# Attention stage of a decoder layer: where the inverse sums are applied, how a score tile is masked, how many key tiles are turned by DMA

## The edit

Eight key tiles of a unit are turned by DMA and five by TensorE. A score tile is masked by two instructions of two PSUM banks each, each with its own wait and signal, and their two row minima are joined. The result of a unit is stored without its inverse sums; the output stage loads the sums beside each tile of the result, and GpSimd multiplies the two before the split. The load of the sums in the attention stage goes, and their store stays.

```diff
-    ND = 7
+    ND = 8
     NP = NT - ND
     DW = ND * P
-    P_AT = (0, 1, 2, 5, 8, 11)
-    P_TILES = (7, 8, 9, 12, 10, 11)
+    P_AT = (0, 1, 2, 5, 8)
+    P_TILES = (8, 9, 10, 12, 11)
     TAIL_AT = P_TILES.index(NT - 1)
     D_AT = [pos for pos in range(NT) if pos not in P_AT]
     AT = {0: 1, 3: 2, 6: 3, 9: 0}
-    TURN_AT = {2: 3, 5: 4, 8: 5, 10: 0, 11: 1, 12: 2}
-    assert NP * BODY % RING == 0 and NP * BODY % TB == 0 and KP == NT * P and len(P_AT) == NP
+    TURN_AT = {2: 3, 5: 4, 10: 0, 11: 1, 12: 2}
+    EXP_AT = {2: 1, 5: 2, 8: 3}
+    FREES_BANK = (NP - TB, NP - TB, NP, TB, TB)
+    assert NP * BODY % RING == 0 and NP == 5 and TB == 3 and KP == NT * P and len(P_AT) == NP
...
-    o_sb = chip.at("o_sb", [P, 2, QW], 51456)
-    inv_b = chip.at("inv_b", [P, QW], 50560)
+    o_sb = chip.at("o_sb", [P, 2, QW], 20864)
     t_min = chip.small("t_min", [P, 2 * QT])
+    t_half = chip.small("t_half", [P, 2, 2 * QT])
...
-        def load_inverse(i, u):
-            wait_apart(sp, inv_out, inv_landed(4 * unit(i, u) + 3), sp_passed)
-            wait_apart(sp, o_done, done(unit(i, u) - 1), sp_passed)
-            sp.dma_start(inv_b[:], iS[unit(i, u)].rearrange("j q -> (j q)").partition_broadcast(P)).then_inc(inv_in, 16)
...
-            if pos == 6:
-                load_inverse(i, u)
...
-            if pos in (2, 5, 8) and after:
-                exp(act, i, u + 1, TURN_AT[pos] - 2)
+            if pos in EXP_AT and after:
+                exp(act, i, u + 1, EXP_AT[pos])
             if pos == NT - 1 and exists(i, u + 2):
                 exp(act, i, u + 2, 0)
             if pos in (2, 8) and after:
-                halves_hi_act(act, i, u + 1, TURN_AT[pos] - 2)
+                halves_hi_act(act, i, u + 1, EXP_AT[pos])
...
-        wait_apart(dve, s_done, done(tile(i, u, j)), dve_passed)
-        dve.tensor_tensor_reduce(banked(p_sb[u % 2][:, j, 0:KP]), psum[:, 0:SB, 0:SW],
-                                 banked(minus_mask[:, j % 2]), guards.score_scale, 3.4028235e38, ALU.add, ALU.min,
-                                 t_min[:, n:n + 1]).then_inc(t_done, 1)
-        wait_apart(dve, t_done, done(tile(i, u, j)), dve_passed)
-        dve.tensor_scalar(t_min[:, n:n + 1], t_min[:, n:n + 1], TOP, None, ALU.add).then_inc(bias_done, 1)
+        for h in range(2):
+            at = slice(SB // 2 * h, SB // 2 * (h + 1))
+            wait_apart(dve, s_done, half_done(tile(i, u, j), h), dve_passed)
+            dve.tensor_tensor_reduce(banked(p_sb[u % 2][:, j, 0:KP])[:, at], psum[:, at, 0:SW],
+                                     banked(minus_mask[:, j % 2])[:, at], guards.score_scale, 3.4028235e38, ALU.add,
+                                     ALU.min, t_half[:, h, n:n + 1]).then_inc(t_done, 1)
+        wait_apart(dve, t_done, half_done(tile(i, u, j), 1), dve_passed)
+        dve.tensor_scalar(t_min[:, n:n + 1], t_half[:, 0, n:n + 1], t_half[:, 1, n:n + 1], TOP, ALU.min, ALU.add
+                          ).then_inc(bias_done, 1)
...
-            dve.wait_ge(inv_in, inv_landed(unit(i, u)))
             dve.wait_ge(o_out[u % 2], landed(BODY * i + u // 2 * 2 - 1))
             wait_apart(dve, pv_done, done(pv_step(i, u, NT - 1)), dve_passed)
-            dve.scalar_tensor_tensor(o_sb[:, u % 2], o_bank(i, u), guards.v_up, inv_b[:], ALU.mult, ALU.mult
-                                     ).then_inc(o_done, 1)
+            dve.tensor_scalar(o_sb[:, u % 2], o_bank(i, u), guards.v_up, None, ALU.mult).then_inc(o_done, 1)
...
-        pe.wait_ge(t_done, done(tile(i, u, j) - 1))
         for b in range(SB):
+            if b % 2 == 0:
+                pe.wait_ge(t_done, half_done(tile(i, u, j) - 1, b // 2))
             w = slice(0, SW if b < SB - 1 else LAST)
             last = product(pe, psum[:, b, w], q_hi[slot][:, q], q_lo[slot][:, q],
                            k_hi[slot][:, b, w], k_lo[slot][:, b, w], True, True)
-        last.then_inc(s_done, 1)
+            if b % 2:
+                last.then_inc(s_done, 1)
...
-            pe.wait_ge(pT_lo_done, done(step - TB))
+            pe.wait_ge(pT_lo_done, done(step - FREES_BANK[n]))
             for j in range(QT):
-                last = pe.transpose(t_bank(m)[:, P * j:P * (j + 1)], p_sb[u % 2][:, j, P * kt:P * (kt + 1)], ident)
+                last = pe.transpose(t_bank(n)[:, P * j:P * (j + 1)], p_sb[u % 2][:, j, P * kt:P * (kt + 1)], ident)
...
+    EARLY_SCALED = {(-2, 4): 0, (-2, 8): 1, (-1, 1): 2}
+    AHEAD_O = LEAD + 2
+    IR = 2
     w_raw = raw[:, 0:WR * 2 * D].rearrange("p (r h n) -> p r h n", r=WR, h=2)
+    inv_b = chip.at("inv_b", [P, IR, W], 51072)
...
+    def load_inverse(sp, n):
+        t, c = tile(n)
+        if n >= IR:
+            sp.wait_ge(o_scaled, SCALED_BEFORE + n - IR + 1)
+        item = t // 2 * QUADS + c
+        sp.dma_start(inv_b[:, n % IR].rearrange("p (u h q) -> p u h q", u=2, h=2),
+                     iS[2 * item:2 * item + 2].rearrange("u (h t) q -> t u h q", t=2)[t % 2].partition_broadcast(P)
+                     ).then_inc(inv_in[n % IR], 16)
...
+            load_inverse(sp, n + OR)
             sp.wait_ge(o_lo_done, n + 1)
             load_o(sp, n + OR)
...
+        scale_o(pool, len(EARLY))
         for n in SLOTS:
+            if len(EARLY) < n + AHEAD_O < STEPS:
+                scale_o(pool, n + AHEAD_O)
...
+    def scale_o(pool, n):
+        pool.wait_ge(o_in[n % OR], 16 * (n // OR + 1))
+        pool.wait_ge(inv_in[n % IR], 16 * (n // IR + 2))
+        pool.tensor_tensor(o_raw[:, n % OR], o_raw[:, n % OR], inv_b[:, n % IR], ALU.mult).then_inc(o_scaled, 1)
+
     def split_hi(act, n):
         if n < JOINT:
             act.wait_ge(w_in[n % WR], 16 * (n // WR + 1))
             act.copy(w_hi[n // 2][:, n % 2 * 2:n % 2 * 2 + 2], w_raw[:, n % WR]).then_inc(w_hi_done, 1)
-        act.wait_ge(o_in[n % OR], 16 * (n // OR + 1))
+        act.wait_ge(o_scaled, SCALED_BEFORE + n + 1)
...
+        wait_attention_stored(dve, chip)
```

More of the change, by code:

```diff
@@ L2004, in attention, with t_bank @@
     low_rows = chip.small("low_rows", [P, 2])
-    def t_bank(m):
-        return psum[:, SB + m % TB, :]
+    def t_bank(n):
+        return psum[:, SB + n % TB, :]
     mask_in, k_in, q_in, v_in = (sem(name) for name in ("consts_in", "k_in", "q_in", "v_in"))
@@ L2019, in attention @@
     turned = [sem(f"pd_in{s}") for s in range(2)]
-    inv_out, inv_in = sem("x_in0"), sem("x_in1")
+    inv_out = sem("x_in0")
     pT_done, pT_lo_done = sem("pT_done"), sem("pT_lo_done")
@@ L2031, in done_down, with half_done @@
         return done(TT + n)
+    def half_done(n, h):
+        return done(2 * n + h)
     def turn_landed(n):
@@ L2397, in split_kq_hi @@
         act.wait_ge(*((k_in, landed(item)) if n < 2 else (scaled, done(item))))
-        act.wait_ge(s_done, done(QT * 2 * (item - 1) - 1))
+        act.wait_ge(s_done, half_done(QT * 2 * (item - 1) - 1, 1))
         act.copy(hi[slot], raw).then_inc(kq_hi, 1)
@@ L2442, in split_p @@
             act.wait_ge(pv_done, done(pv_before(i, u, n)))
-            act.copy(pT_hi[:, m % RING], t_bank(m)).then_inc(pT_hi_act, 1)
+            act.copy(pT_hi[:, m % RING], t_bank(n)).then_inc(pT_hi_act, 1)
             if n == TAIL_AT:
@@ L2520, in split_p @@
             r = slice(0, 96 if n == TAIL_AT else P)
-            dve.tensor_tensor(pT_lo[r, m % RING], t_bank(m)[r], pT_hi[r, m % RING], ALU.subtract).then_inc(pT_lo_done, 1)
+            dve.tensor_tensor(pT_lo[r, m % RING], t_bank(n)[r], pT_hi[r, m % RING], ALU.subtract).then_inc(pT_lo_done, 1)
         def invert(i, u):
@@ L2578, in transpose_p @@
         def transpose_p(i, u, n):
-            m, step, kt = NP * u + n, turn_step(i, u, n), P_TILES[n]
+            step, kt = turn_step(i, u, n), P_TILES[n]
             if n == 0:
@@ L2650, in wait_attention_stored, with wait_inverses_stored, output_and_experts @@
         eng.wait_ge(chip.sem(f"o_out{s}"), landed(B * H // 2 - 1))
-def output_and_experts(chip, oS, x1S, WoT, AT, routeT, BwT, out):
+def wait_inverses_stored(eng, chip, units):
+    eng.wait_ge(chip.sem("x_in0"), landed(TT + 4 * units - 1))
+def output_and_experts(chip, oS, iS, x1S, WoT, AT, routeT, BwT, out):
     sem, psum, ident, raw = chip.sem, chip.psum, chip.ident, chip.raw
@@ L2697, in output_and_experts @@
     o_in = [sem(f"o_in{s}") for s in range(OR)]
+    inv_in, o_scaled = [sem(f"kvw_in{6 + s}") for s in range(IR)], sem("kvw_hi_done")
+    SCALED_BEFORE = 8 + 2 * PRODUCTS + 2
     x1_in, expert_loaded, consts = [sem(f"x1_in{s}") for s in range(2)], sem("consts_in"), sem("ident_done")
@@ L2748, in first_loads @@
             load_o(sp, FIRST_AT[u, pos])
-        if (u, pos) == (3, 0):
+            load_inverse(sp, FIRST_AT[u, pos])
+        if (u, pos) == (3, 1):
             load_o(sp, WR)
+            load_inverse(sp, WR)
     def load_ahead(sp, n):
@@ L2758, in load_ahead @@
                 wait_attention_stored(sp, chip)
+                wait_inverses_stored(sp, chip, 2 * B * G)
+            load_inverse(sp, n + OR)
```

(4 more changed lines are left out.)

## What the kernel has to compute

```python
# x: 4 x 256 x 512, context: 4 x 1601 x 512, 32 query heads, 8 key heads of 128
x = layernorm(x + sparse_gated_ffn(x))
q, k = rmsnorm(x @ Wq.T, q_norm_w), rmsnorm(ctx @ Wk.T, k_norm_w)   # per head
v = ctx @ Wv.T
probs = softmax(q @ k.T / sqrt(128) + mask)                         # rows of 1601 keys
x = layernorm(x + (probs @ v).reshape(256, 4096) @ Wo.T)
x = layernorm(x + top1_lora_experts(x))
```

## The kernel as it stood

| what | before |
|---|---|
| time, median of 3 | 2427.79 us |
| profiled execution: its own time, its span | 2430.8 us, 2430.4 us |
| attention stage in the profile | about 930 to 2217 us |
| busy share from 1000 to 1500 us | PE 98%, DVE 78%, ACT 76%, POOL 75%, DMA engines 83% |
| granted TensorE clock from 1000 to 1500 us | 1.00 |
| chain that ended last, whole span | PE 45%, SPq 33% (line 2192 alone 20%) |
| busy share from 2300 to 2430 us (output stage) | PE 96%, DVE 44%, ACT 20%, POOL 5%, DMA engines 30% |

### Profiler output for the unedited kernel

One profiled execution on the slowest core, in us unless ns is written; L12 is line 12 of the kernel. 1 busy time (PEld: TensorE's weight loads), 2 busy tenths in 40 slices (PEclk: granted clock), 3 DMA queues, 4 the chain that ended last, 5 costly groups with the idle time before them and its releaser, 6 DMA issues.

```text
span 2430.4 us, 45071 instructions
## 1 busy us (share of the span) xinstructions
PE 2383.0 (98%) x12414; PEld 1650.8 (68%) x12414; DVE 1829.1 (75%) x2707; ACT 1593.3 (66%) x3248; POOL 1463.5 (60%) x1365
## 2 busy tenths in 40 slices
PE   9999999999999999999999999999999999999998
PEld 8878888888888886555555555555555555556887
DVE  5899999996865446777777777777777777776544
ACT  3187787787552556677777777777777777776321
POOL 0077877787640236787777777777777777763000
PEclk9999999999999999999999999999999999999999
DMA  6334433443364446888888888888888888879432
GB/s 232 119 101 120 130 106 110 130 112 112 120 211 135 150 133 199 196 177 194 186 197 182 196 183 202 193 184 197 185 198 183 198 183 200 193 145 244 149 109 65
DMA packets 749053, 398.43 MB, mean 164 GB/s; under 512 B 493265, under 2 KB 696145, under 8 KB 748977
## 3 DMA queue, kind: packets, MB, share of 16 engines
q1 hardware_dynamic: 748976, 397.52, 64.6%
HBM read 183.85 MB, written 96.11 MB: 115 GB/s over the span
## 4 chain that ended last, share of the span: by engine, by line
PE 45%; SPq 33%; issue 10%; DMA 8%; DVE 1%; POOL 1%; ACT 1%; POOLq 0%; ACTq 0%; DVEq 0%
SPq L2192 20%; PE banks L206 12%; PE banks L208 11%; PE banks L207 11%; PE banks L1137 8%; DMA inverse_sums<-p_invT 6%; SPq L2199 3%; SPq L2163 2%; SPq L2210 2%; PE banks L436 2%; SPq L2204 1%; SPq L103 1%; SPq L2140 1%; SPq L2157 1%; SPq L104 1%
## 5 line engine op out<-in xcount | busy, mean ns | idle before, releaser
L1058 DVE TENSOR_SCALAR_CACHE_REDUCE flags<-abs_s,thr 128x1376 bf16<-128x1376 f32 x256 | 403.7, 1643 | 1.1
L2521 DVE TENSOR_TENSOR pT_lo<-banks,pT_hi 128x512 f16<-128x512 f32 (+1 forms) x384 | 257.5, 684 | 157.2 <-ACT pT_hi L2443 157.2
L206 PE MATMUL banks<-k_hi,q_hi 128*128 128x416 f16 (+1 forms) x1024 | 342.9, 335 | 8.9 <-DVE t_min L2482 4.5
L207 PE MATMUL banks<-k_lo,q_hi 128*128 128x416 f16 (+1 forms) x1024 | 341.3, 333 | 0.0
L208 PE MATMUL banks<-k_hi,q_lo 128*128 128x416 f16 (+1 forms) x1024 | 341.1, 333 | 0.0
L2443 ACT CAST pT_hi<-banks 128x512 f16<-128x512 f32 x384 | 215.4, 585 | 161.9 <-PE banks L2586 160.9
L2482 DVE CUSTOM_DVE_ANT_0 p_even<-banks,minus_mask,guard_scalars 128x1664 f32<-128x1664 f32 x128 | 249.2, 1947 | 33.3 <-PE banks L208 33.2
L2482 DVE CUSTOM_DVE_ANT_0 p_odd<-banks,minus_mask,guard_scalars 128x1664 f32<-128x1664 f32 x128 | 249.4, 1948 | 30.3 <-PE banks L208 29.4
L2414 ACT ACTIVATE p_even<-p_even,t_min 128x1601 f32<-128x1601 f32 x128 | 209.3, 1635 | 3.0 <-DVE t_min L2486 2.2
L2414 ACT ACTIVATE p_odd<-p_odd,t_min 128x1601 f32<-128x1601 f32 x128 | 209.2, 1634 | 1.0 <-DVE t_min L2486 0.2
L914 ACT ACTIVATE k_sb<-banks,rstd 128x128 f32<-128x128 f32 x392 | 106.8, 384 | 114.6 <-POOL rstd L810 114.6
(11 more groups left out here) (286 smaller groups left out, 6512.3 us busy)
## 6 DMA issues: line engine op xcount, KB each, us to landing
raw<-keys SPq DMA_DIRECT2D x32, 800.5 KB, 4.5
keys<-kT_sb SPq DMA_DIRECT2D x50, 512.0 KB, 5.0
values<-v_sb SPq DMA_DIRECT2D x50, 512.0 KB, 3.6
raw<-values SPq DMA_DIRECT2D x32, 768.0 KB
queries<-qT_sb SPq DMA_DIRECT2D x64, 256.0 KB, 2.7
raw<-queries SPq DMA_DIRECT2D x32, 512.0 KB, 5.3
r_sb<-query_roots SPq DMA_DIRECT2D x32, 512.0 KB, 6.5
inv_b<-inverse_sums SPq DMA_DIRECT2D x64, 256.0 KB, 3.5
```

The costliest lines, as they stand in the source:

```text
L206: pe.matmul(out, a_hi, b_hi, start=start, stop=False)
L207: pe.matmul(out, a_hi, b_lo, start=False, stop=False)
L1058: bits.done(dve.tensor_scalar(flags[:, tt % 2], abs_s[:, tt], thr[:, tt:tt + 1].bitcast(F32), 0.0, ALU.is_lt, ALU.add, accum_out=out[:, tt ...
L2521: dve.tensor_tensor(pT_lo[r, m % RING], t_bank(m)[r], pT_hi[r, m % RING], ALU.subtract).then_inc(pT_lo_done, 1)
```

## Expected

TensorE was taken to bound attention, SyncE's queue close behind. Savings of about 1.1 us a unit (near 68 us) were cut to 0.55, 34 us in all, less about 1 us for the output stage: 2395 us, range 2370 to 2420.

## On the chip

Run time went up by 1.2%.

The kernel takes 2458.34 us after the change (median of 4 runs, 2454.86 to 2460.45) and took 2428.49 us before: a ratio of 1.0121, 95% interval 1.0109 to 1.0133. It is slower by 1.2%, and the forecast was 2395 us.

What follows compares the result with a forecast made beforehand.

Steps and rivals of the forecast that it cites:

- The output stage: Stage after attention: applying the sums there costs about 1 us, since GpSimd has room for the multiplication.
- The eighth tile: Attention stage, TensorE: four transposes of one key tile leave each unit, freeing 0.44 us of the engine.
- The sums out of the attention stage: Attention stage: TensorE's waits for the output behind the inverse sums should go, 0.17 us a unit.
- The masks in halves: Attention stage: the first two banks free earlier, so most waits of scores for the mask, 0.47 us a unit, go.
- the longer transposes: SyncE's queue in attention: eight-tile transposes each hold it 0.14 us more, 1.1 us a unit over eight issues.
- the rival built on it: Longer transposes and fuller DMA engines make SyncE's queue the limit at 19.8 us a unit; 2440 us; slower, chance 0.10.
- The prediction's sum for the queue: SyncE's queue in attention: its work estimated at 18.3 to 18.7 us a unit, level with TensorE's 18.5.
- VectorE, put at 86% busy: Attention stage: VectorE gains two masks' overheads, loses a split of 0.69 us and ends near 86% busy.
- TensorE being 98% busy: Attention stage, 1000 to 1500 us: TensorE is the bound, about 19.6 us a unit, SyncE's queue close behind.

## Review

### Why the prediction was wrong

The change made the kernel slower by 29.9 us, and the main cause is the loading and applying of the inverse sums in the output stage: it lengthened that stage from 205.3 to 242.2 us. With the sums put back into the attention stage, and the rest of the change kept, the output stage took 205.2 us again. The second cause is the eighth tile: with seven tiles turned by DMA, and the rest of the change kept, the kernel took 2437.85 us, 20.5 us less. The gain of the attention stage, 11.0 us in the profile, was too small to pay for it. Putting the sums back also gave up 24.4 us of the attention stage, so the kernel with them back, 2442.86 us, was only 15.5 us under the change. Undoing either part alone thus leaves the kernel slower than before; the masks in halves without the other two parts were not run.

**The output stage: the step that failed most.** The prediction took about 1 us for it, because GpSimd was 5% busy there and had room for a multiplication; this term measured 36.9 us. Room on the engine was the wrong question. TensorE was 97% busy in that stage (199.1 of 205 us), and the change put two things ahead of each of its 64 steps: a load of sums and a multiplication of about 1.4 us. With the loads left out (GpSimd then multiplies by old sums) the stage took 216.1 us and the kernel 2436.27, so the loads are worth 26.1 us of the stage and 22.1 us of the time. About 11 us of the stage are left; the multiplication and a wait of VectorE at the start of the stage stay in that run, and no run parted these two. With the loads the load of a result lands after 4.3 us in place of 2.7, the DMA share is 61% in place of 36% (both from 2240 to 2420 us), and normalised rows and splits come late; TensorE, which waited 0.2 us before, waits 25.4 us, and its granted clock falls to a mean of 0.95, with products at half speed for some 4 us behind the longest wait. The Trainium skill says (DMA: Bandwidth & Descriptors, Two DMAs through the same engine are not ordered) that descriptors of one queue on one engine start in order; the trace fits this in so far as a result's load, issued behind that of its sums, lands 1.6 us later with them, but the traffic alone could do that too. How much of the 26.1 us is this order and how much the traffic is open: no run parted them. A third buffer brought 3 us of the stage, less than the 5 us by which the stages of equal code differ between profiles, and nothing in the time; moving VectorE's wait at the start brought nothing; and taking the inverse roots first on GpSimd brought 11 us of the stage in one profile, in which attention ended 5 us later, but 4 us of the time, within the spread of the runs.

**The eighth tile: the sign was wrong.** The prediction counted 0.44 us of TensorE's time saved in each unit, some 27 us. TensorE did lose those transposes. But with seven tiles by DMA and the rest of the change kept, the attention stage was over 19.3 us earlier. The bound seems to have become the path of the turned tiles: conversion on ScalarE (0.94 us for seven tiles, 1.05 for eight), difference on GpSimd (1.89 and 2.13), transpose (lands after 3.0 and 3.2), then ScalarE's next conversion in the same buffer, which waits for the landing, and behind it in ScalarE's order the splits, and behind those VectorE's taking of the output. The eighth tile makes every link longer, while TensorE's own work in a unit gets 0.44 us shorter, so the path shows more. TensorE's waits for the output and the splits, 9 and 1 us in 1000 before, became 37 and 43. That the eighth tile costs the time is shown by the run; that this path is the bound is read from the waits and not shown. ScalarE's wait for landings alone does not mark it: it was 105 us in 1000 before and 112 after. Another order of turning and an earlier reuse of PSUM banks came with the tile and went with it, and were not tried apart; the waits ahead of TensorE's transposes, 8.9 us in 1000, name no engine.

**The sums out of the attention stage: right in direction, and larger than said.** The prediction gave 0.17 us a unit for TensorE's wait for the output. Measured, with eight tiles, the move saved 24.4 us of the stage, near 0.38 us a unit over 64 units. It shows in TensorE's waits, with eight tiles and the sums put back 55.2 us in 1000 for the output and 58.4 for the splits, and with the sums moved 37.4 and 42.6. But with the sums back VectorE had no wait for the sums themselves before it took the output; what their load held up is more likely SyncE's queue, which has 23% of the chain of waits then and 4% with the sums moved. That the gain came through the queue is read from the chain and not shown apart.

**The masks in halves: right where they could act.** With seven tiles TensorE's wait for the mask fell from 24.1 to 0.2 us in 1000 us. With eight it stayed at 28.9. VectorE's waits for scores, 43 us before, were gone with seven and with eight, so it came late to them in both; with eight it waited longer for ScalarE's splits, 170 us in 1000 against 121. That this held the mask up is not shown. Together with the move of the sums they brought the stage from 2225.1 to 2194.8 us. The halves were not tried alone.

**SyncE's queue: the longer transposes did not come.** The prediction's estimate of 0.14 us more for each transpose, which no row gave, and the rival built on it both missed: the issue took 1.243 us with eight tiles and 1.233 with seven. The queue's share of the chain of waits fell from 33% to 4%. The prediction's sum for the queue was unsound as well: from 19.6 us a unit its terms (1.1 more, 0.39 and 0.55 less) lead to 19.8, which is the rival's, and not to 18.3 to 18.7. VectorE, put at 86% busy, was 78 to 80% busy.

**What the busy share said.** The prediction began with TensorE being 98% busy. The Trainium skill warns of that (Perfetto Trace Analysis, Identifying the Most-Contended Engine): matmul busy time is not a good measure of how near the engine is to its limit. The trace agrees: TensorE was 98% busy before, yet with seven tiles and the other parts of the change the same stage, at 99%, was 30 us shorter. The waits in the rows were the better guide, and those for mask and output were real; what was missing was the path that would be next.

### What to carry to other kernels

Before work is moved into a stage, ask what bounds that stage and how long the way from a load to its use becomes, not whether the engine that gets the work has room. When one engine is relieved, follow the next loop of waits through its buffers: a buffer whose refill waits for a DMA to land can set a period of its own, and more data in each turn lengthens it. Parts of a change with effects of opposite sign are best timed one at a time: here the move of the sums and the masks in halves together gained 30 us in the attention stage, the eighth tile lost 19 us there, and the same move of the sums lost 37 us in the output stage.

### What was not expected of the hardware

- A DMA transpose of 1024 columns held the issuing queue as long as one of 896: 1243 ns against 1233, while it landed 0.2 us later.
- A masking instruction of half the columns took 1076 ns and one of all 1947. The halves overlap in the timeline, the second starting 1.0 us after the first, so two of them cost VectorE 0.1 to 0.2 us more.
- The same 256 KB load of a result landed after 2.7 us in the run without loads of sums and after 4.3 us with 256 KB of sums issued just ahead of it.
- After a wait of 6.6 us TensorE ran at half speed for some 4 us: products started 0.43 us apart, and then 0.23 us.
